# Squares of the Hadamard stage moved from VectorE to ScalarE, in place behind the ReLU, with a new interleaved step order

## The edit

ScalarE squares each pair in place after its ReLU, as a step of its own, and signals b_squared; VectorE's step loses the square and begins with the sum, after a wait for b_squared. The explicit drain of VectorE is kept for the third and fourth pair. A piece of the shared weights gets a wait for the last up-projection. The step orders of all engines are new; of these the ends are shown.

```diff
@@ -39,32 +39,34 @@
 TURNS = {
     "PE": (
...
-        "b2 a2 b1 a7 b1 a2 c1 b1 c2 a2 c2 b1 a1 b2 c1 a2 c1 a2 c1 b1 a2 b1 a1 b1 a2 b1 c2 b2 c2 b3 c1 b1 c3 b2 c2 b4 "
-        "c1 b2 c1 b2 c3 b2 c1 b4 c1 b1 c1 b4 c1 b1 c1 b2 c1 b3 c2 b3 c1 b1 c12"
...
+        "b1 a1 b2 a2 b1 a2 b2 a1 b1 a1 b2 a1 c1 b1 a1 c2 b2 a1 b1 c1 a6 c1 a1 c1 a2 c5 b2 c1 b4 c2 b4 c2 b5 c2 b3 c1 "
+        "b3 c1 b1 c1 b1 c1 b8 c8"
     ),
     "ACT": (
...
-        "s1 r2 s2 c1 b6 c4 r2 c1 b4 c1 b2 c4 r2 c1 b2 c1 r3 b2 s3 b2 s2 b2 s1 b5 s1 c1 b2 c1 b1 r2 s1 c1 r1 s1 r2 b1 "
-        "r2 b2 c2 b1 r4 c1 r1 c12 s7 r2 s1 r1 s2 r2 s1 r7"
...
+        "a5 c1 r2 b1 a1 c1 a1 b2 r1 b1 a1 r5 a1 r1 b1 c1 b2 c2 b1 c1 a8 c1 a1 c7 s3 b6 s4 b2 s1 b2 s1 b2 c2 s3 b3 s1 "
+        "b1 c1 b1 c1 b2 s1 b3 s1 b3 s1 b2 c1 b1 r1 c2 r2 b1 c2 b2 r1 b1 r1 c1 r7 b4 s3 c6 s1 c2 s7 r12"
     ),
     "DVE": (
...
-        "s3 b1 c1 r1 b4 c2 b1 c5 b2 c1 r2 b1 c1 s1 b4 r2 s2 b4 r1 c1 s2 c1 s1 b11 c1 b1 c1 s1 b1 r1 b1 r2 s2 r1 b1 "
-        "c1 r1 b1 r1 s1 r1 b1 r2 b1 c2 r2 s2 b1 r1 c2 b1 c9 s2 c1 s1 c1 s1 r3 s2 r1 s1 r2 s1 r1 s2 r2 s1 r3"
...
+        "r1 b1 c1 s1 b2 c2 b2 s1 b2 s1 b1 c1 r1 b1 r1 c1 b1 r1 c1 r1 b1 r1 b1 r3 b4 c3 s1 c1 s5 c1 s2 c1 s2 c1 s1 c1 "
+        "r12"
     ),
...
     "SP": (
-        "c1 a1 c1 a4 c1 a1 r1 s3 c1 s7 r1 s6 r1 s12 r2"
+        "a1 c2 a3 c1 a1 r1 a1 c1 r1 s16 r1 s12 r2"
     ),
@@ -193,6 +195,7 @@
         b_q = sem("b_q")
         b_up = sem("b_up")
         b_relu = sem("b_relu")
+        b_squared = sem("b_squared")
         b_sq = sem("b_sq")
         b_sqhi = sem("b_sqhi")
         b_sqlo = sem("b_sqlo")
@@ -792,6 +795,10 @@
                 act.activation(sqB[:, p % 2, :, :].rearrange("p h c -> p (h c)"),
                                banks[:, 1024 * (1 + p % 2):1024 * (2 + p % 2)], ACT.Relu).then_inc(b_relu, 1)
 
+            def square_pair(b, p):
+                act.wait_ge(b_relu, HC * b + p + 1)
+                act.activation(sqB[:, p % 2, :, :], sqB[:, p % 2, :, :], ACT.Square).then_inc(b_squared, 1)
+
             def square_high(b, p):
                 act.wait_ge(b_sq, HC * b + p + 1)
                 act.activation(sq16[:, 0, :, p, :], sumdiff[:, p % 2, :, :], ACT.Copy, scale=RS2).then_inc(b_sqhi, 1)
@@ -833,8 +840,12 @@
                         yield
                     relu_pair(b, 0)
                     yield
+                    square_pair(b, 0)
+                    yield
                     for p in range(1, HC):
                         relu_pair(b, p)
+                        yield
+                        square_pair(b, p)
                         yield
                         square_high(b, p - 1)
                         yield
@@ -1554,12 +1565,10 @@
                 dve.drain()
                 dve.tensor_scalar(floor2, floor2, 1e-5, None, ALU.mult)
 
-            def square(b, p):
-                dve.wait_ge(b_relu, HC * b + p + 1)
-                dve.tensor_tensor(sqB[:, p % 2, :, :], sqB[:, p % 2, :, :], sqB[:, p % 2, :, :], ALU.mult)
-
             def sum_and_difference(b, p):
-                dve.drain()
+                dve.wait_ge(b_squared, HC * b + p + 1)
+                if p >= 2:
+                    dve.drain()
                 dve.tensor_tensor(sumdiff[:, p % 2, 0, :], sqB[:, p % 2, 0, :], sqB[:, p % 2, 1, :], ALU.add)
                 dve.tensor_tensor(sumdiff[:, p % 2, 1, :], sqB[:, p % 2, 0, :], sqB[:, p % 2, 1, :],
                                   ALU.subtract).then_inc(b_sq, 1)
@@ -1622,8 +1631,6 @@
                     scales_ahead()
                     yield
                     for p in range(HC):
-                        square(b, p)
-                        yield
                         sum_and_difference(b, p)
                         yield
                         if p:
@@ -1717,6 +1724,8 @@
                 yield
                 for n, (src, c0, cn) in enumerate(SHARED_PIECES):
                     dve.wait_ge(sw_hi, n + 1)
+                    if n == len(GATE_PIECES) - 2:
+                        dve.wait_ge(b_up, HC * BATCH)
                     dve.scalar_tensor_tensor(sw16[src][:, 1, c0:c0 + cn], stage[n % 3][:, 0:cn], WS,
                                              sw16[src][:, 0, c0:c0 + cn], ALU.mult, ALU.subtract).then_inc(sw_lo, 1)
                     yield
```

More of the change, by code:

```diff
@@ L41 @@
     "PE": (
[5 rows of a table removed]
[6 rows of a table added]
     ),
     "ACT": (
[5 rows of a table removed]
[5 rows of a table added]
     ),
     "DVE": (
[6 rows of a table removed]
[7 rows of a table added]
     ),
     "POOL": (
-        "a3 b1 a3 b1 a1 c1 a2 r2 a1 b1 a1 c1 a1 r2 b1 c1 r2 c1 r2"
+        "a3 b1 a3 c1 b1 a1 r1 a1 r1 a1 c1 b1 a1 r1 a1 r1 a1 c1 b1 r2 c1 r2"
     ),
     "SP": (
-        "c1 a1 c1 a4 c1 a1 r1 s3 c1 s7 r1 s6 r1 s12 r2"
+        "a1 c2 a3 c1 a1 r1 a1 c1 r1 s16 r1 s12 r2"
     ),
```

## The program it belongs to

```python
def hbitlinear(x, w, bits):
    xh = fwht(x)                    # Hadamard rotation of the last axis
    xq = act_quant(xh, bits)        # 8 bits, one scale per row
    wq = weight_quant(w)            # ternary
    return jnp.einsum('bsh,oh->bso', xq, wq)

h = hbitlinear(hidden_states, w_up, 8)     # 512 -> 1024
h = jnp.square(jax.nn.relu(h))
out = hbitlinear(h, w_down, 8)             # 1024 -> 512

x = x + jnp.tanh(g_ffn[0]) * _L0_ffn_ref(_layernorm(x, axis=-1), L0_ffn_w_up, L0_ffn_w_down)
```

## Baseline

| what | before |
|---|---|
| median of 3 runs | 1307.3 us |
| profiled execution, its time / its span | 1302.98 us / 1301.2 us |
| PE (TensorE) busy | 1133.8 us, 87% |
| DVE (VectorE) busy | 802.0 us, 62% |
| ACT (ScalarE) busy | 582.8 us, 45% |
| first shared matmuls (L1299) on the chain that ended last | at 516.42 us |
| idle of PE ahead of L1135 (the second rotation), x256 | 7.0 us, 6.9 of it until DVE L1569 |

### Its profile

How to read it: one execution, slowest core, us unless ns; L and a number is a source line. 1 busy time by engine, 2 the same in 40 slices (tenths; PEclk the granted TensorE clock), 3 DMA queues, 4 the chain that set the end, 5 groups by cost and what they waited for, 6 DMA issues and landing times.

```text
span 1301.2 us, 16484 instructions
## 1 busy us (share of the span) xinstructions
PE 1133.8 (87%) x6516; PEld 684.0 (53%) x6516; DVE 802.0 (62%) x1411; ACT 582.8 (45%) x871; POOL 165.1 (13%) x163
## 2 busy tenths in 40 slices
PE   3557779988897975997999998999999999999768
PEld 2335445555444442443444444777777777775323
DVE  5577877998877965252221221776777677773665
ACT  3754655766778564320120211555555555551110
POOL 0000000000000000005760000000000000001776
PEclk9579889999998987998999998999999999999989
DMA  8240140161031235923553002899999999974666
GB/s 324 73 162 1 33 146 1 49 227 48 1 126 66 67 99 131 358 92 138 210 204 66 1 1 98 241 301 288 315 320 296 297 273 282 276 217 170 202 211 201
DMA packets 181244, 215.03 MB, mean 165 GB/s; under 512 B 90800, under 2 KB 126256, under 8 KB 180656
## 3 DMA queue, kind: packets, MB, share of 16 engines
q1 hardware_dynamic: 170928, 180.43, 45.9%
q0 software_dynamic: 10240, 33.56, 7.7%
HBM read 125.62 MB, written 67.37 MB: 148 GB/s over the span
## 4 chain that ended last, share of the span: by engine, by line
PE 49%; DMA 5%; DVE 3%; POOL 2%; issue 2%; ACT 1%; DVEq 0%; POOLq 0%
PE banks L1338 20%; PE banks L1299 13%; PE banks L1350 9%; PE banks L1317 7%; DMA rows_mem<-expert_rows,small_u 4%; POOL rows_mem L663 2%; DVE X L1888 1%; PE banks L1280 0%; DVE arena L1851 0%; DVE arena L1822 0%; DVE arena L1825 0%; ACT arena L942 0%; DMA expert_rows<-arena 0%; DMA arena<-in_L_ffn_sw_down_dram 0%; ACT arena L939 0%
## 5 line engine op out<-in xcount | busy, mean ns | idle before, releaser
L1338 PE MATMUL banks<-rows_mem,arena 128*128 128x256 f16 (+1 forms) x2304 | 259.5, 274 | 6.5 <-DVE arena L1851 5.6
L1338 PEld LDWEIGHTS banks<-rows_mem,arena 128*128 128x128 f16 (+1 forms) x2304 | 235.5, 107 | 32.9 <-issue 7.1
L1299 PE MATMUL banks<-rowsT_mem,arena 128*128 128x512 f16 x924 | 205.3, 383 | 14.5 <-DVE arena L1720 14.5
L1299 PEld LDWEIGHTS banks<-rowsT_mem,arena 128*128 128x128 f16 x924 | 91.0, 99 | 126.3 <-DVE arena L1720 15.3
L663 POOL DMA_INDIRECT rows_mem<-expert_rows,small_u x64 | 71.2, 1112 | 546.6 <-DMA expert_rows<-arena 515.9
L1317 PE MATMUL banks<-arena 128*128 128x512 f16 x528 | 119.3, 390 | 23.8 <-DVE arena L1825 14.1
L1350 PE MATMUL banks<-arena 128*128 128x512 f16 (+1 forms) x576 | 129.8, 379 | 0.4 <-DVE arena L1871 0.4
L939 ACT ACTIVATE arena<-banks 128x512 f32<-128x512 f32 x44 | 26.1, 593 | 186.0 <-PE banks L1299 186.0
L1317 PEld LDWEIGHTS banks<-arena 128*128 128x128 f16 x528 | 52.4, 100 | 90.6 <-issue 16.3
L1822 DVE SCALAR_TENSOR_TENSOR arena<-banks,arena 128x512 f32<-128x512 f32 x44 | 30.4, 692 | 104.0 <-ACT arena L939 102.8
L1350 PEld LDWEIGHTS banks<-arena 128*128 128x128 f16 (+1 forms) x576 | 56.1, 98 | 61.9 <-issue 0.8
(11 more groups left out here) (200 smaller groups left out, 1579.2 us busy)
## 6 DMA issues: line engine op xcount, KB each, us to landing
dispatched_rows<-arena SPq DMA_DIRECT2D x4, 4096.0 KB, 15.3
expert_rows<-arena SPq DMA_DIRECT2D x32, 512.0 KB, 5.4
rows_mem<-in_L_ffn_w_gate_dram SPq DMA_DIRECT2D x16, 704.0 KB, 6.1
rows_mem<-in_L_ffn_w_up_dram SPq DMA_DIRECT2D x16, 704.0 KB, 7.5
arena<-in_L_ffn_w_gate_dram SPq DMA_DIRECT2D x16, 704.0 KB, 5.2
arena<-in_L_ffn_w_up_dram SPq DMA_DIRECT2D x16, 704.0 KB, 6.8
shared_pairs<-arena SPq DMA_DIRECT2D x3, 2816.0 KB, 24.0
rows_mem<-in_L_ffn_w_down_dram SPq DMA_DIRECT2D x16, 512.0 KB, 4.5
```

The lines of the kernel that those rows point to most:

```text
L1299: last = pe.matmul(bank[4 + 2 * (c % 2) + w], wt[:, wp, j, c * P:(c + 1) * P], XRT[:, b, xp, j, :], start=(n == 0 and j == 0), stop=(n == ...
L1338: last = pe.matmul(bank[2 + c][0:fn, w * CAP:(w + 1) * CAP], wt[:, wp, j, f0:f0 + fn], erT[s][:, xp, j, :], start=(n == 0 and j == 0), sto ...
```

## Expected

Up to about 480 us VectorE and TensorE together were taken to bound the kernel, afterwards TensorE's shared and expert matmuls. 1307 - 9 (squares) - 2 (join) = 1296 us, range 1284 to 1307 us at 8 in 10.

## Measured

Change in run time: +2.9%.

The changed kernel takes 1345.03 us (median of 4 runs, 1343.57 to 1346.51) against 1307.86 us for the kernel before: 37.2 us slower, a ratio of 1.0289 with an interval of 1.0269 to 1.0308. The forecast was 1296 us.

The account below looks back on a forecast made before the run.

Parts of the forecast that it names:

- 2 us gained at the join: Where front meets shared stage: fewer leftover attention steps behind the Hadamard stage may save about 2 us.
- The cost of the instruction: Sixteen in-place ScalarE squares over 1024 columns, between 1.022 us ReLU and 1.056 us scaled copy: about 16.6 us.
- ScalarE has room: Interleaved front: ScalarE, busy 35.42 us from 240 to 300 us, absorbs the squares; some 9 of 19.5 us reach the end.
- The strongest way to the other side: Join: Hadamard stage ends later, eleven last weight pieces run alone behind it, adding some 15 us, about 1311 us; slower 0.11.

## Looking back

### Why the prediction was wrong

The forecast was that taking sixteen squares off VectorE would make the kernel some 11 us faster. It became 37.2 us slower, and the main cause is the new step order, not the square. With the new order and the squares left on VectorE the kernel took 1358.86 us, 52.8 us over the kernel before; with the old order and the squares moved alone, 1314.89 us, 8.8 us over it. In the table the start is the conversion of the router's weights, which the new order makes ScalarE's first step; the join is what ScalarE and VectorE do between the end of the Hadamard stage (475 to 523 us, by kernel) and the shared expert; the front is all the rest that is new: the interleaved part up to that end, and with it the orders of the other engines and the added wait at one weight piece, at which the trace after shows no standing. Each part is the new one or, where it isn't named, the old one. Every number is the difference from the kernel before in the same runs:

| new order, by part | squares on VectorE | squares on ScalarE |
|---|---|---|
| none of it (the old order) | 0 | +8.8 us |
| the front only | +27.3 us | +14.4 us |
| front and join | not run | +22.9 us |
| front, join and start | +52.8 us | +37.2 us |

- **The new order was given no price, but for 2 us gained at the join. That is the step that failed.** The forecast took the new order as one that flows at least as well as the old. It costs 52.8 us with the squares on VectorE, and 28.4 us on top of the squares moved alone (37.2 - 8.8). Which of its three parts costs most depends on where the squares are. With the squares on ScalarE, as in the changed kernel, the old order stands at 8.8 us and the new front at 14.4, the join adds 8.4 and the start 14.3. With the squares on VectorE the front alone costs 27.3 us. There, TensorE's wait for VectorE's low parts ahead of the second rotations of the Hadamard stage rises from 6.9 to 25.7 us. A second feature was tried by itself: the old order lets TensorE run such rotations while ScalarE rounds rows for TensorE's next transposes, and the new one doesn't. TensorE's waits at those transposes are 17.0 us in place of 4.6 us in the new front with the squares on ScalarE, and doing the same in the old order alone cost 12.1 us. How the 27.3 us divide between these and other changes of the order stays open.
- **The start was overlooked.** The first entry of ScalarE's new order is a step on the router's weights. In the kernel before the second transfer of these weights was issued at 25.37 us and took 9.4 us to land, so at about 34.8 us, while ScalarE's first normalization stood at 15.91 us. So a delay of some 19 us could have been read from that trace; in the kernel after ScalarE stood for 24.0 us, and its first normalization came 19.7 us later. Putting this one step back gave 14.3 us.
- **The join had the wrong sign.** A gain of 2 us was forecast, as fewer attention steps were left behind the Hadamard stage. What counts is which step comes first: three weight pieces, whose transfers stand behind 12.86 us of transposing ones, were put ahead of the attention's last normalization, and ScalarE waited 20.44 us for the first of them. Putting the old join back gave 8.4 us.
- **The cost of the instruction was right.** Squares on ScalarE were put at about 1.04 us each, 16.6 us in all. They took 1.057 us, 16.9 us in all.
- **"ScalarE has room" held in the new order and failed in the old one.** It was read from busy shares of 60 us, 35.42 of 60 in one of them, and about half of VectorE's 19.5 us, some 9 us, was expected to reach the end. In the new order, which leaves ScalarE a step for each square, the moved squares were a gain of 12.8 us (with the new front alone) to 15.6 us (with all of the new order): TensorE's wait for the low parts is 13.3 us in place of 25.7. In the old order they were a loss of 8.8 us: from 320 to 340 us ScalarE was busy for 19.2 of 20 us in the kernel before, as the Hadamard steps of one batch meet the rounding of the next, and VectorE's freed 19.5 us turned into 20.0 us of new waits for ScalarE. The shares of 60 us could not tell the two cases apart, so that this term had the right sign in the new order is luck. The Trainium skill, "Perfetto Trace Analysis", section "Optimizing Scalar/DVE Operations", says that offloading work to ScalarE may make sense when VectorE is saturated. VectorE's 54.38 of 60 us came near that case; by the run with the old order it wasn't enough of a reason.
- **The strongest way to the other side** was that the weight pieces, which wait for the end of the Hadamard stage, run alone with their transfers behind it and add 15 us to the join, for 1311 us in all. It named the right place, and 8.4 us came of it; but the pieces did not run alone, they held back the attention's last rows, and the join is one of three costs. The range ended at 1307 us.

Costs of runs and of parts are differences of medians; waits and points of time are from the profiled executions.

### What to carry to other kernels

When the order of an engine is fixed, read a new order step by step for the first thing that can't be ready: a step that waits for a transfer, placed ahead of ready work, holds up every engine that needs what stands behind it. Here 24.0 us of waiting at the start cost 14.3 us of the kernel. Before moving work to an engine with "room", look at its busy time in slices as long as the work itself, at the moment when the work comes. And when a change brings a new order along, time the order without the change and the change without the order: here they were +52.8 and +8.8 us, and not their sum but +37.2 us together.

### What was not expected of the hardware

More waiting went with a lower clock of TensorE. From 320 to 350 us the kernel before has a granted clock of 1.00, the upper of its two levels (2.4 GHz; the lower is 1.2 GHz). With the squares moved in the old order, TensorE had been busy for 6.31 of the 10 us from 310 to 320; the clock there was 0.79, then 0.86, 0.83 and 0.66 up to 350 us, means between the two levels, and 1.00 again from 350 us on, where TensorE was busy all the time. How much of the 8.8 us this is was not separated.
